# Row logits staged once per three key tiles and copied by ScalarE, in an attention and spectral-mixing kernel

## The edit

In the first five pairs the 16 rows of a key-row group are loaded once, into one of three staging buffers (`row_strip`) that lie on the same partitions, 96 to 111. ScalarE copies them from there into the three copies of `q1[c]`, one copy (both heads) for each slot but the last three of a chunk: after the exponentials of every even slot it makes the copies of the slot before and of this one. TensorE waits for the copy, not for the load. SyncE loads three strips at the start, and then one per three slots, two strips ahead. The last pair loads its rows as before.

```diff
+NST = 3
+ROWS_AT = slice(D + 2 * KW, D + 2 * KW + 2 * KR)
+def strip_rows(n, c, i):
+    return (n * QC + c) * (KI - 1) + i - 1
+def strip_of(load):
+    return load // (KI - 1) // QC, load // (KI - 1) % QC, load % (KI - 1) + 1
+STRIPS = LAST * QC * (KI - 1)
+def strips_of(buffer):
+    return (STRIPS - buffer + NST - 1) // NST
...
+            strip = sb("row_strip", [P, NST, 2, QMAX])
...
+                def load_strip(load):
+                    n, c, i = strip_of(load)
+                    if load >= NST:
+                        sp.wait_ge(rows_copied, KG * (load - NST + 1))
+                    for part in range(2):
+                        at = ROWS_AT.start + part * KR
+                        sp.dma_start(strip[at:at + KR, load % NST, :, 0:QN[c]],
+                                     relH[n, :, part].rearrange("s k q -> k s q")[
+                                         i * KR:(i + 1) * KR, :, Q0[c]:Q0[c] + QN[c]]
+                                     ).then_inc(rows_loaded[load % NST], 16)
...
-                        if i + 1 < KI and more:
-                            for part in range(2):
-                                load_rows(sp, n, c, i + 1, j, part, rows_loaded[j])
+                        if more and i >= 1 and j == 0 and strip_rows(n, c, i) + NST - 1 < STRIPS and strip_rows(n, c, i) >= 1:
+                            load_strip(strip_rows(n, c, i) + NST - 1)
...
+                for load in range(NST):
+                    load_strip(load)
                 for n in range(NP):
                     pair(n)
...
-                        if i >= 1:
-                            pe.wait_ge(rows_loaded[j], (n * QC + c) * ((KI - 1) * 32) + i * 32)
+                        if i >= 1 and n < LAST:
+                            pe.wait_ge(rows_copied, KG * strip_rows(n, c, i) + j + 1)
+                        elif i >= 1:
+                            pe.wait_ge(rows_loaded[j], strips_of(j) * 32 + c * ((KI - 1) * 32) + i * 32)
...
+                def copy_strip(n, m):
+                    c, t = m // KT, m % KT
+                    i, j = t // KG + 1, t % KG
+                    if i == KI:
+                        return
+                    load = strip_rows(n, c, i)
+                    act.wait_ge(rows_loaded[load % NST], (load // NST + 1) * 32)
+                    nc.scalar.activation(q1[c][ROWS_AT, :, j], strip[ROWS_AT, load % NST, :, 0:QN[c]], ACT.Copy
+                                         ).then_inc(rows_copied, 1)
...
                         if n < LAST:
+                            if m % WB == 0:
+                                for of in range(max(m - WB + 1, 0), m + 1):
+                                    copy_strip(n, of)
+                            elif m == SLOTS - 1:
+                                copy_strip(n, m)
                             continue
```

More of the change, by code:

```diff
@@ L1131, in attend @@
         rows_loaded = [sem(f"rows_loaded{j}") for j in range(KG)]
+        rows_copied = sem("rows_copied")
         qa_loaded = [sem(f"qa_loaded{i}") for i in range(2)]
```

## What the kernel has to compute

```python
def layer0(x):                                # x: (2, 48, 48, 768), 12 heads of 64 channels
    q, k, v = split_heads(gn(x) @ qkv_w + qkv_b)
    attn = (q * 64 ** -0.5) @ k.T             # 2304 x 2304 for each head
    rel_h = einsum('bhwc,hkc->bhwk', q, Rh)   # row logits: (query, key row)
    rel_w = einsum('bhwc,wkc->bhwk', q, Rw)   # column logits: (query, key column)
    attn = attn + rel_h[..., :, None] + rel_w[..., None, :]
    return x + softmax(attn) @ v @ proj_w + proj_b

def layer1(x):                                # spectral mixing
    z = rfft2(gn(x)); z = block_mlp(z)        # 8 blocks of 96 channels, complex
    return x + irfft2(z)
```

## Where the time went without the edit

| what | us |
|---|---|
| three runs, median (lowest to highest) | 1877.84 (1875.35 to 2085.76) |
| the profiled execution's own time | 1876.59 |
| its span on the slowest core, core 5 | 1874.7 |
| spans of all cores | 1856.8 to 1874.7 |
| TensorE matmul busy in the span | 1788.6 (95%) |
| VectorE busy | 1428.0 (76%) |
| ScalarE busy | 723.0 (39%) |
| DMA queue of SyncE, ScalarE and the loads (q1) | 187.77 MB |

### Profiler output for the unedited kernel

How to read it: one execution, slowest core, us unless ns; L and a number is a source line. 1 busy time by engine, 2 the same in 40 slices (tenths; PEclk the granted TensorE clock), 3 DMA queues, 4 the chain that set the end, 5 groups by cost and what they waited for, 6 DMA issues and landing times.

```text
span 1874.7 us, 29355 instructions; the slowest of 8 cores (1856.8 to 1874.7 us)
## 1 busy us (share of the span) xinstructions
PE 1788.6 (95%) x10734; PEld 1231.9 (66%) x10734; DVE 1428.0 (76%) x1720; ACT 723.0 (39%) x1400; POOL 228.6 (12%) x383
## 2 busy tenths in 40 slices
PE   4899999999899999999899999999999999999897
PEld 3788888999655565656565665556565664655667
DVE  6745555598698898998789998998899986665433
ACT  1433331000244444444444444444444445555331
POOL 0000000000101222121211122121212111100000
PEclk9899999999999999999999999999999999999988
DMA  6366777554456445344734456344735346532104
GB/s 193 101 200 206 225 220 214 140 137 105 126 111 146 115 112 152 95 111 103 159 95 118 99 117 147 97 113 102 173 88 124 90 96 154 131 88 64 47 8 117
DMA packets 193782, 236.25 MB, mean 126 GB/s; under 512 B 28935, under 2 KB 180127, under 8 KB 193339
## 3 DMA queue, kind: packets, MB, share of 16 engines
q1 hardware_dynamic: 159921, 187.77, 39.0%
q0 software_dynamic: 15104, 34.48, 7.3%
q10 hardware_dynamic: 18615, 12.12, 2.5%
HBM read 166.00 MB, written 68.27 MB: 125 GB/s over the span
## 4 chain that ended last, share of the span: by engine, by line
PE 64%; DMA 7%; SPq 1%; ACT 1%; DVE 1%; issue 0%; ACTq 0%; DVEq 0%
PE attend_sum L1546 22%; PE attend_s L1577 12%; PE attend_guest L1467 11%; PE attend_s L1578 11%; DMA attend_q_block_last<-row_logits_scratch 3%; DMA space<-row_logits_scratch 3%; PE attend_guest L1501 2%; PE attend_guest L1483 1%; PE mix_ps L1953 1%; SPq L406 1%; PE mix_ps L2039 1%; PE mix_ps L1997 1%; PE mix_ps L1983 1%; PE mix_ps L1984 1%; PE mix_ps L2013 0%; ACT attend_prob L1659 0%
## 5 line engine op out<-in xcount | busy, mean ns | idle before, releaser
L1659 ACT ACTIVATE attend_prob<-attend_s 128x480 f32<-128x480 f32 (+1 forms) x1080 | 540.4, 553 | 627.4 <-PE attend_s L1578 622.1
L1701 DVE TENSOR_REDUCE attend_part_max<-attend_guest 128x1 f32<-128x768 f32 x540 | 507.7, 950 | 110.5 <-PE attend_guest L1467 109.3
L1733 DVE TENSOR_TENSOR attend_prob_sum<-attend_prob_sum,attend_prob 128x960 f32<-128x960 f32 (+1 forms) x480 | 539.9, 1125 | 28.4 <-ACT attend_prob L1659 25.0
L1546 PE MATMUL attend_sum<-attend_prob,space 128*64 128x480 f32 (+1 forms) x2160 | 479.9, 566 | 0.0
L1577 PE MATMUL attend_s<-space 128*128 128x480 f32 (+1 forms) x1080 | 416.2, 385 | 31.0 <-DMA space<-row_logits_scratch 14.7
L1578 PE MATMUL attend_s<-space 113*128 113x480 f32 x864 | 330.3, 382 | 0.0
L1467 PEld LDWEIGHTS attend_guest<-ka,qa 128*128 128x128 f32 x1080 | 183.4, 189 | 176.8 <-issue 104.7
L1467 PE MATMUL attend_guest<-ka,qa 128*128 128x384 f32 x1080 | 297.6, 362 | 0.1
L1546 PEld LDWEIGHTS attend_sum<-attend_prob,space 128*64 128x64 f32 x2160 | 134.4, 137 | 220.5 <-issue 136.5
L1577 PEld LDWEIGHTS attend_s<-space 128*128 128x128 f32 x1080 | 204.3, 189 | 103.2 <-issue 35.7
L767 PE MATMUL prepare_product<-space,prepare_w_split 128*128 128x480 f32 (+1 forms) x1008 | 229.0, 383 | 7.8 <-DVE space L972 4.2
(11 more groups left out here) (150 smaller groups left out, 1236.9 us busy)
## 6 DMA issues: line engine op xcount, KB each, us to landing
space<-k_split_scratch SPq DMA_DIRECT2D x108, 192.0 KB, 4.2
space<-row_logits_scratch SPq DMA_DIRECT2D x600, 30.0 KB
space<-q_split_scratch SPq DMA_DIRECT2D x48, 360.0 KB
q_split_scratch<-prepare_qk_split SPq DMA_DIRECT2D x24, 480.0 KB, 4.0
k_split_scratch<-prepare_qk_split SPq DMA_DIRECT2D x48, 240.0 KB, 3.4
space<-q_split_scratch SPq DMA_DIRECT2D x48, 240.0 KB
row_logits_scratch<-prepare_row_split SPq DMA_DIRECT2D x72, 144.0 KB, 3.2
column_logits_scratch<-prepare_column_split SPq DMA_DIRECT2D x36, 288.0 KB, 5.0
```

Source lines behind the costliest of these rows:

```text
L1546: mm = nc.tensor.matmul(psO[s * D:(s + 1) * D, 0:QN[c]], v[:, v_tile(t), s * D:(s + 1) * D], prob[:, (n * SLOTS + m) % NPB, s, 0:QN[c]], s ...
L1659: nc.scalar.activation(prob[:, (n * SLOTS + m) % NPB, s, 0:QN[c]], psS[(2 * m + s) % NSB][:, 0:QN[c]], ACT.Exp).then_inc(exped, 1)
L1701: nc.vector.tensor_reduce(part_max[:, half, t, j:j + 1], psG[g][:, :, 0:HN], mybir.AxisListType.XY, ALU.max).then_inc(guest_read, 1)
L1733: nc.vector.tensor_tensor(sums, sums, prob[:, buf, :, 0:QN[c]], ALU.add).then_inc(added, 1)
```

## Forecast, written ahead of the run

The prediction took TensorE to bound the kernel in the first five head pairs. From 1877.8 us it took 18 for row waits and 1 for the clock, and added 6 for late exponentials: about 1865 us, range 1850 to 1886 us.

## Timing with the edit

The edit saved 1.0% of the run time.

With the change the kernel takes 1858.92 us, the median of four runs (1856.24 to 1862.81), against 1877.28 us (four runs, 1875.35 to 2085.76) for the kernel before. The ratio is 0.990 with a 95% interval of 0.9867 to 0.9933: 18.4 us or 1% faster, the interval being 13 to 25 us, inside the 2% either way to which the prediction gave 0.89. It said 1865 us. In some executions cores ran at a lower granted clock; comparisons leave those out, and a median span given for even or odd cores is over all executions, but only over the cores whose granted clock was 0.984 or more.

The account below looks back on a forecast made before the run.

Parts of the forecast that it names:

- the mechanism that was named: First five head pairs: rows loaded once, two groups (about 14 us) ahead, so TensorE waits only for a ScalarE copy long done.
- That TensorE bounds the stage and its idle time is the wait for row logits: First five head pairs: TensorE busy 1029.6 of 1051 us; nearly all 21.4 us idle is score matmuls awaiting row-logit DMAs.
- I take back 18 us: First five head pairs: 18 of the 20.9 us that TensorE waits for row-logit DMAs would be regained.
- 1 us more from the clock: TensorE's granted clock, 0.98 in the first pair against 0.99 and better later: 1 us gained.
- I charge 6 us: Chunk starts: a copy of the sums comes first, next exponentials start 0.5 to 1 us late; 6 us over 25 chunks.
- The strongest way to the other side: Copy pairs overflow ScalarE's gap, delaying VectorE; TensorE waits 0.3 us in 225 two-slot periods: +68, about 1927 us; over 2% slower: 0.08.

## Afterwards

### Why the prediction was right, and where its terms were off

The forecast was 1865 us with a range of 1850 to 1886 us; measured were 1858.92 us. The direction held, and so did the mechanism that was named. The gain was 6 us larger than forecast, 18.4 instead of 13 us. It came that near in part by luck: what the row loads cost was put too low and what the copies cost was put too low as well, and the two errors work against each other.

**That TensorE bounds the stage and its idle time is the wait for row logits: right.** The kernel before had 20.9 us of such matmul waits in the first five head pairs on its slowest core. The changed kernel has none there but one of 1.2 us, which already belongs to the last pair; that pair kept the old loads, and it kept its waits, 7.7 us more on that core. From the second pair on no matmul waits for a copy. At the start of the stage one does in effect: the first copy stands 2.3 us waiting for its strip, the exponentials behind it are late, and TensorE waits 3.2 us, the longest wait of this stage that the change left on that core up to the last pair.

**The term "I take back 18 us": mis-sized.** It counted only the idle time ahead of matmuls that waited for rows. With the row loads of these pairs left out altogether, the even cores' span fell from 1862.4 to 1836.4 us and the odd cores' from 1872.7 to 1842.6 us: the loads cost 26 and 30 us, before any copies. The prediction took them for a question of lead only, that is, of how early a load is issued. Their number costs as well. With the staging kept but every strip loaded three times, so that bytes and number of loads were those of the kernel before, no matmul waited for a row, but on one core 11.5 us of waits for the next pair's value tiles stood in their place. Even cores gained 5.9 us and odd cores 7.9 us (ratio 0.9949, 0.9922 to 0.9977), against 1.0% for the whole change.

**The term "1 us more from the clock": this step failed, with the wrong sign.** From 490 to 530 us, where the stage starts, the eight cores' granted clock was 0.91 to 1.00 before and 0.87 to 0.91 with the change; the medians are 0.96 and 0.91. The difference over 40 us is about 2 us lost, as an estimate. On core 3 of the changed kernel the clock fell to 0.50 after the wait of 3.2 us behind ScalarE's first copy. With neither row loads nor copies, core 0 had no such gap and kept 1.00, and no core was below 0.96. With the copies alone, the clock was 0.91 on six cores and 0.96 on two, so the copies at the stage's start are enough to lower it. These are one profile of each kernel.

**The main cause of the 18.4 us is that TensorE no longer pays for the row loads, less what the copies cost.** There are two roads to it, and they overlap. One is the lead: with all the loads kept and each issued early enough to be off TensorE's path, the slowest core gained 0.5%, about 9.6 us, the copies paid for. The other is the number: with a third of the loads at the old lead and no copies (and wrong scores, as two groups kept stale rows), the even cores' span fell by 20.9 us and the odd cores' by 25.2 us (ratio 0.9844, 0.9775 to 0.9913), more than the change gained. So in the order lead first, then fewer loads, each gives about half of the 18.4 us, but fewer loads alone took off most of what the loads cost. The halves belong to the order and not to the kernel. What ScalarE's copies buy in this light is above all that one load can serve three groups.

Once the lead is there, the fewer loads show mostly on the odd cores, which had set the time: their spans were some 11 us longer than the even cores' before, and level with them after. Whether it is the bytes on the DMA engines or SyncE's issue slots that make the values late was not tried.

**The term "I charge 6 us" for late exponentials at chunk starts: right in cause, somewhat low in size.** A pair takes 204.3 us with neither row loads nor copies, 205.6 us with copies alone and 205.7 us with the change. That is 1.3 us for each of five pairs, 6.5 us, and in the pair that was compared weighing by weighing 1.2 of the 1.3 us stand at chunk starts. There the copy-out of the sums and a strip's copy come first, and four exponentials follow without a gap. Over the whole run, the start of the stage included, the copies took 7 to 11 us off what leaving out the row loads had gained. One copy takes 993 ns where 1.00 us was read from a copy of all 128 partitions: 16 partitions cost as much as 128. The Trainium skill, on the page "ScalarE: Activation LUTs", section "What ACT_TABLE_LOAD costs", states 186 ns plus 0.833 ns for each element of a partition for an instruction with immediate scale and bias. The copy is given no scale or bias tile; an estimate by that page for 960 columns is 986 ns, and the trace agrees with 993.

**The strongest way to the other side, a pair of copies that does not fit TensorE's weighing time: it did not come.** Two copies take 1.90 us and the gap is 2.16 us. Copies alone, added to the kernel before, moved the cores' medians by 2.5 to 3.3 us (ratio 1.0009, 0.997 to 1.0047), far from the 68 us of that case.

**What was not weighed:** the last pair. It was left as it was, yet on two odd cores it took 218 and 221 us where the kernel before had at most 214.4 us; on the others it stayed at 211 to 214 us. With the row loads of the five pairs left out, two odd cores took 217 and 218 us for it, so this is not a matter of the copies; its cause stays open. On the slowest core its row waits are the largest of this stage that are left.

The Trainium skill, on the page "DMA: Bandwidth & Descriptors", section "Rules for kernel authors", says to issue a DMA early and to wait on its semaphore late, so that its fixed cost overlaps with work. The change does this to loads of 30 KB. The kernel that loaded every strip three times has this, with the copies, and not the fewer loads, and it was 0.5% faster than the kernel before.

### What to carry to other kernels

A load that goes out only when its buffer comes free, a few microseconds ahead of its use, can be paid for by the engine that uses it, here with 14 to 23 us of waits on a core; a small staging buffer and a copy by an engine with idle time take it off the path. The buffer does more than start the load early: it lets one load serve several uses, and here fewer loads were worth at least as much as earlier ones. Check where the copy goes in that engine's order: it is free only where that engine would have waited, and here it cost 1.3 us a pair, nearly all at the chunk starts. Look also at the first use, where nothing has been loaded ahead: there the wait only moved, from TensorE's row load to ScalarE's first copy. When pricing repeated loads, do not stop at the waits that carry their name (20.9 us on the slowest core): run the kernel without them (30 us on the odd cores), because part of their price can stand under the name of another load, as the values' did here.

### What the runs showed of the hardware

The odd cores suffer more from the same program. With the loads of the kernel before and no staging their median span is 10 to 12 us longer than the even cores'. With staging and as many loads it is 8 to 10 us longer. With a third of the row loads or none it is 6 us longer, with copies but no row loads 3 us, and with the change it is equal. No run here shows why.

ScalarE's copy from SBUF to SBUF takes 993 ns for 16 partitions and 960 columns, 1004 ns for 128 partitions and 960 columns, and 834 ns for 16 partitions and 768 columns. So its time goes by the columns, and an eighth of the partitions saves nothing.

TensorE's granted clock was 0.50 in the stretch after gaps of 2.9 us (kernel before, core 5) and 3.2 us (changed kernel, core 3) at the start of the stage; that is the lower of its two levels, 1.2 GHz. In that stretch of the changed kernel eight weighing matmuls took 3.47 us, where eight took 1.83 us once the clock was back at 1.00.
